# Expert stage of a cross-attention and mixture-of-experts kernel: a second buffer for each place's gathered rows and scaled results, with loops over two pairs

### Which function is being tuned?

```python
def ffn(x, w_gate, wi_0, wi_1, wo):            # D = 512, E = 8, K = 2, M = 256
    xf = x.reshape(-1, d)
    top_logits, top_idx = jax.lax.top_k(jnp.dot(xf, w_gate), K)
    weights = jax.nn.softmax(top_logits, axis=-1)
    flat_idx = top_idx.reshape(-1)
    sort_order = jnp.argsort(flat_idx)
    sorted_x = jnp.take(xf, sort_order // K, axis=0)
    group_sizes = jnp.bincount(flat_idx, length=E)
    h0 = jax.lax.ragged_dot(sorted_x, wi_0, group_sizes)
    h1 = jax.lax.ragged_dot(sorted_x, wi_1, group_sizes)
    out_sorted = jax.lax.ragged_dot(jax.nn.silu(h0) * h1, wo, group_sizes)
    # put back in order, and for each token the sum of its two results, weighted
x = x + attention(layernorm(x), ctx, itok)
x = x + ffn(layernorm(x))
```

### What was edited?

xg, ysb and the index tiles idg and ids get two buffers for each place, used in turn (k). GpSimd waits for the transposes of one pair earlier before it picks the indices, and for the landing of the gather before, before it issues the next. VectorE waits for the landing of the add before the last one; GpSimd waits for the last one itself before it adds. The first six pairs are written out on TensorE and VectorE, the others are in loops over two pairs.

```diff
--- before.py
+++ after.py
@@ -51,6 +51,7 @@
 FIRST = [max(0, 2 * (e - 2)) for e in range(E)]
 TILES = max(f + min(T // P * (E - e), 2 * T // P - 1 + E - e) for e, f in enumerate(FIRST))
 PAIRS = TILES // 2
+assert PAIRS % 2 == 0
 WI = 2 * DC * 2 * M
 WO = M // P * D
 EARLY = 3
@@ -324,7 +325,7 @@
 
         t_ge, t_at = (wi[0:1, EARLY * WI + i * E * AHEAD:EARLY * WI + (i + 1) * E * AHEAD].bitcast(F32)
                       .rearrange("p (e t) -> p e t", e=E) for i in range(2))
-        xg = [sb(f"xg{s}", [P, D], F32) for s in range(2)]
+        xg = [[sb(f"xg{s}{k}", [P, D], F32) for k in range(2)] for s in range(2)]
         xgT_hi = [sb(f"xgT_hi{s}", [P, DC, P], F32R) for s in range(2)]
         xgT_lo = [sb(f"xgT_lo{s}", [P, DC, P], F32R) for s in range(2)]
         inter = [sb(f"inter{s}", [P, M], F32) for s in range(2)]
@@ -332,9 +333,10 @@
         iT_lo = [sb(f"iT_lo{s}", [P, M // P, P], F32R) for s in range(2)]
         wo_hi = [sb(f"wo_hi{s}", [P, WO], F32R) for s in range(2)]
         wo_lo = [sb(f"wo_lo{s}", [P, WO], F32R) for s in range(2)]
-        ysb = [sb(f"ysb{s}", [P, D], F32) for s in range(2)]
-        idg = [sb(f"idg{s}", [P, 1], I32) for s in range(2)]
-        ids = [sb(f"ids{s}", [P, 1], I32) for s in range(2)]
+
+        ysb = [[sb(f"ysb{s}{k}", [P, D], F32) for k in range(2)] for s in range(2)]
+        idg = [[sb(f"idg{s}{k}", [P, 1], I32) for k in range(2)] for s in range(2)]
+        ids = [[sb(f"ids{s}{k}", [P, 1], I32) for k in range(2)] for s in range(2)]
 
 
         filled = {k: sem(f"filled{k}") for k in (0, 1, 5, 6, 7)}
@@ -929,12 +931,12 @@
 
             X_BANK, H_BANK, I_BANK, Y_BANK = ps[0:2], ps[2:4], ps[4:6], ps[6:8]
 
-            def turn_tokens(s, n):
+            def turn_tokens(s, n, k):
 
                 pe.wait_ge(x_got[s], n * 16)
                 wait(pe, xt_done[s], n - 1)
                 for c in range(DC):
-                    ins = pe.transpose(X_BANK[s][:, c * P:(c + 1) * P], xg[s][:, c * P:(c + 1) * P], ident)
+                    ins = pe.transpose(X_BANK[s][:, c * P:(c + 1) * P], xg[s][k][:, c * P:(c + 1) * P], ident)
                 ins.then_inc(xt_full[s], 1)
 
             def up(i, wait_weights):
@@ -970,10 +972,10 @@
                     ins = pe.transpose(I_BANK[s][:, c * P:(c + 1) * P], inter[s][:, c * P:(c + 1) * P], ident)
                 ins.then_inc(it_full[s], 1)
 
-            def pair(i, wait_weights, first=False):
+            def pair(i, k, wait_weights, first=False):
                 up(i, wait_weights)
                 for s in range(2):
-                    turn_tokens(s, i + 2)
+                    turn_tokens(s, i + 2, 1 - k)
                 if not first:
                     down(i)
                 for s in range(2):
@@ -981,13 +983,13 @@
 
 
             pe.wait_ge(map_ready, 1)
-            turn_tokens(0, 1)
-            turn_tokens(1, 1)
-            pair(0, True, first=True)
-            with pe.Fori(1, E - EARLY + 1) as i:
-                pair(i, True)
-            with pe.Fori(E - EARLY + 1, PAIRS) as i:
-                pair(i, False)
+            turn_tokens(0, 1, 0)
+            turn_tokens(1, 1, 0)
+            for i in range(E - EARLY + 1):
+                pair(i, i % 2, True, first=(i == 0))
+            with pe.Fori((E - EARLY + 1) // 2, PAIRS // 2) as m:
+                for k in range(2):
+                    pair(m * 2 + k, k, False)
             down(PAIRS)
 
 
@@ -1679,18 +1681,19 @@
                 dve.tensor_tensor(wo_lo[s][:, :], wos[:, bass.ds(ex * WO, WO)], wo_hi[s][:, :].bitcast(F32),
                                   ALU.subtract).then_inc(wo_split[s], 1)
 
-            def scaled(n):
+            def scaled(n, k):
 
                 cols = [dve.value_load(col_of[0:1, bass.ds(n * 2 + (s - 2), 1)], min_val=0, max_val=PADCOL)
                         for s in range(2)]
                 for s in range(2):
                     dve.wait_ge(y_full[s], n)
 
-                    dve.wait_ge(y_added[s], n * 16)
-                    dve.tensor_scalar(ysb[s][:, :], Y_BANK[s][:, :], listed[:, bass.ds(cols[s], 1), 1].bitcast(F32),
+
+                    wait(dve, y_added[s], n * 16 - 16)
+                    dve.tensor_scalar(ysb[s][k][:, :], Y_BANK[s][:, :], listed[:, bass.ds(cols[s], 1), 1].bitcast(F32),
                                       None, ALU.mult).then_inc(y_done[s], 1)
 
-            def pair(i, first=False):
+            def pair(i, k, first=False):
                 for s in range(2):
                     dve.wait_ge(sil_done[s], i + 1)
                     dve.tensor_tensor(inter[s][:, :], H_BANK[s][:, M:2 * M], inter[s][:, :], ALU.mult)\
@@ -1698,20 +1701,20 @@
                 for s in range(2):
                     tokens_turned(s, i + 2)
                 if not first:
-                    scaled(i)
+                    scaled(i, 1 - k)
                 for s in range(2):
                     inner_turned(s, i)
                 for s in range(2):
                     wo_of_tile(s, i)
 
-            split(EARLY)
-            pair(0, first=True)
-            with dve.Fori(1, E - EARLY) as i:
-                split(i + EARLY)
-                pair(i)
-            with dve.Fori(E - EARLY, PAIRS) as i:
-                pair(i)
-            scaled(PAIRS)
+            for i in range(E - EARLY + 1):
+                if i < E - EARLY:
+                    split(i + EARLY)
+                pair(i, i % 2, first=(i == 0))
+            with dve.Fori((E - EARLY + 1) // 2, PAIRS // 2) as m:
+                for k in range(2):
+                    pair(m * 2 + k, k)
+            scaled(PAIRS, 1)
 
 
         @block.gpsimd
@@ -1804,57 +1807,57 @@
                 pool.wait_ge(xn2_st[s], 16 * G)
             pool.wait_ge(spare_st, 16)
 
-            def pick(t, s, before):
-
-                wait(pool, x_got[s], before)
+            def pick(t, s, k, turned):
+
+
+                wait(pool, xt_full[s], turned)
                 col = pool.value_load(col_of[0:1, bass.ds(t, 1)], min_val=0, max_val=PADCOL)
-                pool.tensor_copy(idg[s][:, :], listed[:, bass.ds(col, 1), 0]).then_inc(idg_ready, 1)
-
-            def fetch(s, order):
-
+                pool.tensor_copy(idg[s][k][:, :], listed[:, bass.ds(col, 1), 0]).then_inc(idg_ready, 1)
+
+            def fetch(s, k, got, order):
+
+                wait(pool, x_got[s], got)
                 hold(pool, idg_ready, order)
-                pool.indirect_dma_start(xg[s][:, :], None, xn2_rows,
-                                        bass.IndirectOffsetOnAxis(ap=idg[s][:, 0:1], axis=0)).then_inc(x_got[s], 16)
-
-            def gather(t, s, before, order):
-                pick(t, s, before)
-                fetch(s, order)
-
-            for s in range(2):
-                gather(s, s, 0, s + 1)
-            for s in range(2):
-                pool.wait_ge(xt_full[s], 1)
-                gather(2 + s, s, 16, s + 3)
-
-            def gather_next(i):
+                pool.indirect_dma_start(xg[s][k][:, :], None, xn2_rows,
+                                        bass.IndirectOffsetOnAxis(ap=idg[s][k][:, 0:1], axis=0)).then_inc(x_got[s], 16)
+
+            for i in range(2):
                 for s in range(2):
-                    pick(i * 2 + (4 + s), s, i * 16 + 32)
+                    pick(i * 2 + s, s, i, 0)
+                    fetch(s, i, i * 16, i * 2 + s + 1)
+
+            def gather_next(i, k):
                 for s in range(2):
-
-                    pool.wait_ge(xt_full[s], i + 2)
-                    fetch(s, i * 2 + (s + 5))
-
-            def add(n):
-
+                    pick(i * 2 + (4 + s), s, k, i + 1)
                 for s in range(2):
-
-                    pool.wait_ge(y_added[s], n * 16)
+                    fetch(s, k, i * 16 + 32, i * 2 + 6)
+
+            def add(n, k):
+
+                for s in range(2):
+
+                    wait(pool, y_added[s], n * 16 - 16)
                     col = pool.value_load(col_of[0:1, bass.ds(n * 2 + (s - 2), 1)], min_val=0, max_val=PADCOL)
-                    pool.tensor_copy(ids[s][:, :], listed[:, bass.ds(col, 1), 0]).then_inc(ids_ready[s], 1)
+                    pool.tensor_copy(ids[s][k][:, :], listed[:, bass.ds(col, 1), 0]).then_inc(ids_ready[s], 1)
                 for s in range(2):
                     other = pool.value_load(wait_of[0:1, bass.ds(n * 2 + (s - 2), 1)], min_val=16, max_val=16 * AHEAD)
                     pool.wait_ge(ids_ready[s], n)
                     pool.wait_ge(y_done[s], n)
 
+                    pool.wait_ge(y_added[s], n * 16)
+
                     hold(pool, y_added[1 - s], other)
-                    pool.indirect_dma_start(out, bass.IndirectOffsetOnAxis(ap=ids[s][:, 0:1], axis=0), ysb[s][:, :],
-                                            None, compute_op=ALU.add).then_inc(y_added[s], 16)
-
-            gather_next(0)
-            with pool.Fori(1, PAIRS) as i:
-                gather_next(i)
-                add(i)
-            add(PAIRS)
```

(11 more changed lines are left out.)

### What does the profiler show before the change?

How to read it: one execution, slowest core, us unless ns; L and a number is a source line. 1 busy time by engine, 2 the same in 40 slices (tenths; PEclk the granted TensorE clock), 3 DMA queues, 4 the chain that set the end, 5 groups by cost and what they waited for, 6 DMA issues and landing times. The chain is left out here.

```text
span 1731.5 us, 33460 instructions
## 1 busy us (share of the span) xinstructions
PE 1608.9 (93%) x9912; PEld 1404.0 (81%) x9913; DVE 1181.5 (68%) x2496; ACT 754.0 (44%) x2033; POOL 490.0 (28%) x655
## 2 busy tenths in 40 slices
PE   6799999999999999999999999999984999999993
PEld 4698988989898898989889898988973777778873
DVE  6556777767677776767777676777765765556652
ACT  4243535435353543535354453535442544444441
POOL 1101121212112121211212121121202655566653
PEclk9879999999999999999999999999996999999997
DMA  9101010011101001110100110010305655556554
GB/s 276 37 25 37 25 36 30 30 42 42 36 24 36 30 30 42 42 36 24 36 30 30 42 42 35 26 36 18 103 25 173 174 98 99 95 100 112 101 99 71
DMA packets 59719, 105.34 MB, mean 61 GB/s; under 512 B 8880, under 2 KB 18352, under 8 KB 59696
## 3 DMA queue, kind: packets, MB, share of 16 engines
q0 software_dynamic: 18928, 39.66, 12.8%
q1 hardware_dynamic: 40768, 65.40, 11.2%
HBM read 68.53 MB, written 36.50 MB: 61 GB/s over the span
## 5 line engine op out<-in xcount | busy, mean ns | idle before, releaser
L1015 ACT ACTIVATE probs<-probs,negmax 128x128 f32<-128x128 f32 x512 | 198.7, 391 | 91.8 <-DVE negmax L1251 91.8
L999 ACT ACTIVATE tT_hi<-bank 128x512 fp32r<-128x512 f32 x256 | 150.7, 595 | 190.6 <-PE bank L764 148.0
L1757 POOL TENSOR_TENSOR rotc<-rotc,rots 128x256 f32<-128x256 f32 x64 | 47.4, 740 | 603.8 <-DVE rots L1290 603.8
L999 ACT ACTIVATE q_abs<-bank 128x512 fp32r<-128x512 f32 x192 | 114.7, 598 | 208.5 <-PE bank L695 121.6
L1208 DVE TENSOR_TENSOR tT_lo<-bank,tT_hi 128x512 fp32r<-128x512 f32 x256 | 174.6, 687 | 44.7 <-ACT tT_hi L999 44.0
L606 PE MATMUL bank<-Bo_hi,tT_hi 128*128 128x512 f32 x512 | 204.4, 399 | 0.2 <-DVE tT_lo L1208 0.2
L608 PE MATMUL bank<-Bo_hi,tT_lo 128*128 128x512 f32 x512 | 202.0, 395 | 0.0
L607 PE MATMUL bank<-Bo_lo,tT_hi 128*128 128x512 f32 x512 | 201.8, 394 | 0.0
L1208 DVE TENSOR_TENSOR q_abs<-bank,q_abs 128x512 fp32r<-128x512 f32 x192 | 129.6, 688 | 71.3 <-ACT q_abs L999 68.0
L1850 POOL DMA_INDIRECT rows_out<-ysb,ids x72 | 131.0, 1819 | 84.8 <-issue 55.7
L1690 DVE TENSOR_SCALAR ysb<-bank,listed 128x512 f32<-128x512 f32 x72 | 54.0, 751 | 140.5 <-DMA rows_out<-ysb,ids 139.5
(11 more groups left out here) (246 smaller groups left out, 4547.8 us busy)
## 6 DMA issues: line engine op xcount, KB each, us to landing
xin<-x SPq DMA_DIRECT2D x16, 512.0 KB, 4.1
x<-x SPq DMA_DIRECT2D x32, 256.0 KB, 2.7
xn<-ctx SPq DMA_DIRECT2D x16, 512.0 KB, 3.4
rows_out<-x SPq DMA_DIRECT2D x32, 256.0 KB, 2.0
xn_rows<-xn SPq DMA_DIRECT2D x32, 256.0 KB, 2.0
wi<-L_ffn_wi SPq DMA_DIRECT2D x16, 512.0 KB
wo_r<-L_xattn_W_o SPq DMA_DIRECT2D x4, 1024.0 KB, 10.1
wos<-L_ffn_wo SPq DMA_DIRECT2D x8, 512.0 KB, 5.9
```

The lines of the kernel that those rows point to most:

```text
L999: act.activation(dst, o[:, n0:n1], ACT.Copy).then_inc(hi_done, 1)
L1015: ins = act.activation(probs[:, h, :], probs[:, h, :], ACT.Exp, bias=negmax[:, h:h + 1], accum_out=rowsum[:, h:h + 1])
L1757: pool.tensor_tensor(c_[:, :, 0:h], c_[:, :, 0:h], s_[:, :, h:R], ALU.subtract).then_inc(rot_done, 1)
```

### What were the times without the change?

| what | before |
|---|---|
| time, median of three (us) | 1733.12 |
| the profiled execution's own time (us) | 1733.29 |
| its span (us) | 1731.5 |
| mean granted TensorE clock | 0.969 |
| TensorE busy | 1608.9 us (93%) |
| VectorE busy | 1181.5 us (68%) |
| ScalarE busy | 754.0 us (44%) |
| GpSimd busy | 490.0 us (28%) |

### What happened to the run time?

Faster: a run takes 1.3% less time than it did.

The changed kernel takes 1708.42 us, the median of four runs (1702.36 to 1716.74), against 1732.31 us for the kernel before, now also over four runs: a ratio of 0.987, with a 95% interval of 0.9831 to 0.9909. The profiled execution of the change took 1716.74 us with a span of 1715.0 us and a mean granted clock of 0.97; the one of before had a span of 1731.5 us. Of the 16.5 us between the two spans, the stretch between the first and the last transposes of gathered rows gave 14.2 (374.7 to 360.5 us), the end behind the last transposes 5.2 (35.7 to 30.5 us), and the start of the stage came 2.9 us later.

What follows compares the result with a forecast made beforehand. The prediction took TensorE to bound the expert stage, with at most 17 us to gain. It counted 11.1 us of gather waits and half of 5.2, 13.7 us: 1733.1 - 13.7 = 1719.4, forecast 1719 us, between 1706 and 1732.

Steps and rivals of the forecast that it cites:

- TensorE sets the pair, 9.55 us: Expert stage: TensorE sets a pair of tiles at about 9.55 us, busy 39.93 of 40 us in one middle stretch.
- The gathers go a pair earlier, so TensorE's 11.1 us of waits for gathered rows are saved: Expert stage: gathers go about one pair earlier, so a 4.2 us delay misses TensorE; 11.1 us counted as gain.
- VectorE's waits for landings, 139.5 us, mostly off the path: VectorE's scaling: it may go without the landing; 139.5 us of waits, mostly off the path, so wo_lo comes earlier.
- GpSimd drops its waits ahead of the index copies, 22.9 us, and so has a lower floor: GpSimd's index copies: landing waits of 22.9 and 5.4 us go, lowering its floor from about 380 to some 352 us.
- TensorE's floor, 17 us under the time of the stage: Expert stage: TensorE's floor is 380 - 17 = 363 us, so the gain is at most 17 us.
- The waits of the adds on each other stay, 28.1 us: GpSimd's adds: seven waits for the other place's add to land, 28.1 us in all, stay since adds keep their order.
- The end: End of the kernel: a GpSimd that lags there may take a little of the gain; no size given.
- half of the 5.2 us wait for wo_lo: TensorE's one wait of 5.2 us for the low half of wo: half of it counted as gain.
- The strongest way to the other side, 0.8 us a pair from index arithmetic in the unrolled loops: GpSimd in unrolled loops: 0.8 us more a pair, 29 us over 36 pairs, about 1740 us; slower by over 1%: 0.07.

### Why was the prediction right in its direction and wrong in its reason?

**The outcome and its main cause.** Forecast were 1719 us (1706 to 1732); measured were 1708.42 us, ratio 0.987, close to the lower end of the range. That is faster by over 1%, which had been given 0.38, less than the 0.55 for a change within 1%. The main cause is a second buffer for a tile of 128 indices. With a single one GpSimd had to wait, ahead of each index copy for an add, until the add before in that place had landed. This closed a ring of second add, landing, index copy, first add and second add, of 9.6 to 9.9 us a pair mostly, and 3.8 us more at each of seven changes of expert, against the 9.53 us that TensorE needs. In 34 of 35 rounds the copy followed the landing by 0.78 to 0.79 us. With two buffers for this tile alone, everything else single, the kernel took 1695.84 us, ratio 0.9811, where the same kernel without them took 1729.43; with two for the scaled results alone, 1723.3 us, ratio 0.9952. The whole change gained less than this tile alone. In its trace the two index copies of the next gathers are held, at two of the changes of expert, until VectorE is done with the low half of wo (2.6 and 2.9 us in place of 0.9), and TensorE then waits for 3.1 us; that this is the difference is argued, not shown.

**"TensorE sets the pair, 9.55 us".** This is the step that failed first. The prediction took TensorE as the engine that paces the stage and added up its idle time as the most that could be won, 17 us. TensorE's own pair was sized rightly (9.53 us), but it was not what set the pace. A busy time of 39.93 of 40 us was read as full; 199 instructions ran there where 204 run after the change. Pauses of up to 1.5 us between a pair's transposes of the inner result and the next pair's first product, where 0.35 would do, stood in the timeline as "issue" or not at all, 12.3 us too much in all, and were not looked for. The Trainium skill, "Perfetto Trace Analysis", section "Tensor Engine Instruction (MATMUL, LD_WEIGHTS)", says that the end of a TensorE instruction is estimated from its size; the trace agrees, in that single products of 0.39 us begin every 0.23 us. Starts and counts are the safer reading. That TensorE followed was shown by taking its pauses out: with its expert numbers loaded once, ahead of the loops (which leaves out the right choice of weights), they fell to 0.7 us, and the kernel still took 1729.64 us against 1730.44, now waiting for gathered rows instead.

**"The gathers go a pair earlier, so TensorE's 11.1 us of waits for gathered rows are saved".** Wrong. With the second buffers for gathered rows and the new loops, but single results and indices, the kernel took 1730.09 us, ratio 0.9997, and TensorE waited 13.0 us for rows in place of 11.1. The gathers were late because GpSimd was, not because their buffer was taken. In the whole change these waits still are 9.1 us, so this term gave 2.0 us. With the gathers as before and two buffers for results and indices, 1711.78 us, ratio 0.9885, the gain was there all the same.

**"VectorE's waits for landings, 139.5 us, mostly off the path".** Right in size, since taking them away alone gave half a per cent, but for a mixed reason: these waits made wo_lo, the low half of wo, late and so TensorE's pauses; with two buffers for the scaled results alone the pauses went and waits for gathered rows came (18.7 us with slow transposes, 1723.3 us in all).

**"GpSimd drops its waits ahead of the index copies, 22.9 us, and so has a lower floor".** The right row, used wrongly. It was subtracted from a sum of GpSimd's time that was taken as uncritical. It was the wait that closed the ring. A ring that binds shows only a small wait at each of its members, as the rest of the round is work and landing time, so 22.9 us told little of its price. TensorE's floor, 17 us under the time of the stage, was no floor either: with the second index tile alone the stretch of transposes fell by 25.9 us, from 374.7 to 348.8. GpSimd's own work did not bind either: freed of the ring it caught up, behind a change of expert, in rounds of mostly 8.1 to 8.9 us.

**The waits of the adds on each other stay, 28.1 us.** Right: 26.0 us in the change. They are harmless as long as the round has slack, as the kernel with two buffers for the index tiles of the adds alone shows: 31.5 us of them, and TensorE waits for a gathered row once, for 0.2 us.

**The end, and "half of the 5.2 us wait for wo_lo".** That one wait ends at 1705.20 us, behind the last transposes, so it belongs to the end; it fell to 3.3 us, 1.9 gained where 2.6 were counted. The rest of the end was left out of the sum, or thought to cost something. In all it went from 35.7 to 30.5 us, 5.2 us gained: the first of the last adds goes out 5.1 us after the transposes in place of 8.8 us, and the last ones follow each other without an index copy and a scaling between.

**The strongest way to the other side, 0.8 us a pair from index arithmetic in the unrolled loops.** Did not come: the loops alone took 1729.43 us, ratio 1.0. No run shows the 0.8 us. By its own terms (29 us less 28) this way also led to some 1734 us, and the 1740 rested on a tail without a price.

**The sum.** 13.7 us were forecast, from gathers and half of a wait for wo_lo; the two spans differ by 16.5 us, the medians by 23.9. Where TensorE lost less, it is 12.1 us of pauses, 5.2 at the end and 2.1 at gathered rows. That the sum came near is chance: its largest term, 11.1 us, measured 2, the pauses were not in it, of the end only the wait for wo_lo was, and the ring behind them all was not seen.

### What carries over to other kernels?

A single small buffer can pace a stage: follow each wait for the landing of a transfer round to the same instruction one turn later, add up the ring, and compare it with the busiest engine's own turn; the length of the wait at that buffer says nothing of what it costs. That an engine shows 99% busy does not prove it the bound: count its instructions per stretch, or take one of its own costs away, and see whether the time moves. When a change has several buffers in it, try each alone; here the smallest, 128 indices, gave 1.9% alone, and the larger ones added nothing to it; with the scaled results doubled as well the time was 1711.78 us, not 1695.84.

### What did the runs show of the hardware?

In the kernel before, an accumulating indirect DMA of 128 rows from SBUF to DRAM lands 4.7 to 8.2 us after its issue, 5.2 in the median, while GpSimd is busy with it for 1.6 to 3.0 us: the landing, not the issue, is the long part of a ring.

Two register loads on TensorE's queue behind its last wait made the next pair begin about 3.4 us after that wait ended; with the loads taken out the pauses fell from 12.3 to 0.7 us in all. They are hidden as long as that wait ends early: in the change it ends 4.3 us or more ahead of the transposes of the inner result, and no pause is over 0.37 us.

A wait of some 3 us for gathered rows costs TensorE more than itself, as the granted clock is low behind it (0.91 in the mean from 1380 to 1420 us). In the change, after a wait of 3.05 us, it is 0.50 from 1396.2 to 1399.3 us, the level of 1.2 GHz, and back at 1.00, 2.4 GHz, from 1402.6 us on; a product takes 0.63 us meanwhile in place of 0.40. Two stretches, with the columns as above, and lines of the timeline:

```profile
1396.20:1399.30 3.10, 2.83 (x10) 2.27 (x11) 0.69 (x1) 1.18 (x2) 2.73 (x3) 0.50 0.47 90
1402.60:1406.00 3.40, 3.40 (x19) 2.80 (x18) 1.81 (x4) 2.27 (x4) 2.39 (x4) 1.00 0.58 160
```

```profile
1396.18 1.11 PE L939 MATMUL bank<-cst,xg 128*128 128x128 f32 x4 [3.05 <-DMA xg<-xn_rows,idg]
...
1399.33 0.63 PE L610 MATMUL bank<-wo_hi,iT_lo 128*128 128x512 f32 x1
...
1402.79 0.40 PE L610 MATMUL bank<-wo_hi,iT_lo 128*128 128x512 f32 x1
```
